# Attention keys of two batches in one product of 512 columns, and the context transposed four batches ahead

## The diff under test

Context of 256 columns is now transposed four batches ahead, and kept transposed for four batches. Keys are made once for each pair of batches, 12 products of 512 columns, of which a step makes the six of one half of the channels. ScalarE then evicts 512 columns at once, and GpSimd makes their low part. The keys of the 257th rows of all 64 batches come from four plain float32 products in the first phase, are split by VectorE there, and are copied into the last column of the keys, once for each pair. The diff, cut to its core:

```diff
                                   AX.X, ALU.add).then_inc(made_dve, 1)
                 dve.wait_ge(in_v, 96)
                 dve.wait_ge(tailT_ok, 1)
-                whole = ((at.wk, wk), (at.wv, wv), (at.tailT, tailT))
+                whole = ((at.wk, wk), (at.wv, wv))
                 for part, x in whole:
                     high_part(dve, part[:, 0], x[:]).then_inc(high_ok, 1)
-                dve.wait_ge(high_ok, 3)
+                dve.wait_ge(high_ok, 2)
                 for part, x in whole:
                     low_part(dve, part[:, 1], x[:], part[:, 0]).then_inc(low_ok, 1)
                 dve.wait_ge(vtail_ps, 1)
+                dve.tensor_tensor(ktail[:], pV[:, 2 * P:2 * P + DC * B].rearrange("p (c b) -> p c b", c=DC),
+                                  at.bk[:, :].unsqueeze(2).broadcast_to((P, DC, B)), ALU.add).then_inc(ktail_ok, 1)
+                dve.wait_ge(ktail_ok, 1)
+                high_part(dve, at.ktail[:, 0], ktail[:]).then_inc(ktail_ok, 1)
+                dve.wait_ge(ktail_ok, 2)
+                low_part(dve, at.ktail[:, 1], ktail[:], at.ktail[:, 0]).then_inc(ktail_ok, 1)
                 dve.tensor_tensor(at.vtailT[:], pV[:, P:P + DC * B].rearrange("p (c b) -> p c b", c=DC),
                                   at.bvT[:, :].unsqueeze(2).broadcast_to((P, DC, B)), ALU.add).then_inc(vtail_ok, 1)
 
...
                 ins.then_inc(tailT_ps, 1)
                 pe.wait_ge(tailT_ok, 1)
                 pe.wait_ge(in_v, 96)
-                for c in range(DC):
-                    for e in range(DC):
-                        ins = pe.matmul(pV[:, P + c * B:P + (c + 1) * B], wv[:, e, c * P:(c + 1) * P], tailT[:, e, :],
-                                        start=(e == 0), stop=(e == DC - 1))
+                for n, w in enumerate((wv, wk)):
+                    for c in range(DC):
+                        for e in range(DC):
+                            ins = pe.matmul(pV[:, (n + 1) * P + c * B:(n + 1) * P + (c + 1) * B],
+                                            w[:, e, c * P:(c + 1) * P], tailT[:, e, :],
+                                            start=(e == 0), stop=(e == DC - 1))
                 ins.then_inc(vtail_ps, 1)
                 pe.wait_ge(id_ok, 1)
                 for i in range(4):
...
         rows = sb("ctx_rows", [P, NBUF, KC * D])
-        ctxT = sb("ctxT", [P, 2, 2, DC, SW])
-        k_in = sb("kT_in", [P, 2, DC, S])
-        kT = sb("kT", [P, 2, 2, DC, SW])
+        ctxT = sb("ctxT", [P, 2, 2, DC, 2, KC * P])
+        k_in = sb("kT_in", [P, DC, 2, KC * P])
+        kT = sb("kT", [P, 2, 2, DC, 2, SW])
...
             step(0, 0, 0)
             for j in range(1, BT + 1):
                 step(j, j, 0)
-            with eng.Fori(1, NT - 1) as t:
+            with eng.Fori(1, NT - 2) as t:
                 for j in range(1, BT + 1):
                     step(t * BT + j, j, t)
-            for j in range(1, BT):
-                step((NT - 1) * BT + j, j, NT - 1)
+            for t in (NT - 2, NT - 1):
+                for j in range(1, BT + 1 if t < NT - 1 else BT):
+                    step(t * BT + j, j, t)
             last()
+
+        def pair(j, t):
+
...
                             at.qmask[:, :].unsqueeze(1).unsqueeze(3).broadcast_to((P, DC, HG, L)), ALU.mult)
                     ins.then_inc(qbd_ok, 1)
 
-                def keys_low(k, i):
-                    for c in range(DC):
-                        pool.wait_ge(k_ok, 2 * k + c + 1)
-                        low_part(pool, kT[:, i, 1, c, 0:S], k_in[:, i, c, :], kT[:, i, 0, c, 0:S]
-                                 ).then_inc(klow_ok, 1)
-
-                def low(k, i):
+                def keys_low(n, i, c):
+                    pool.wait_ge(k_ok, 2 * n + c + 1)
+                    low_part(pool, kT[:, i, 1, c, :, 0:KC * P], k_in[:, c], kT[:, i, 0, c, :, 0:KC * P]
+                             ).then_inc(klow_ok, 1)
+
+                def low(k, r):
                     pool.wait_ge(high_ok, k + 1)
-                    low_part(pool, ctxT[:, i, 1, :, 0:KC * P], ctx_in[:, i, :, :], ctxT[:, i, 0, :, 0:KC * P]
+                    i, e = r // 2, r % 2
+                    low_part(pool, ctxT[:, i, 1, :, e, :], ctx_in[:, e, :, :], ctxT[:, i, 0, :, e, :]
                              ).then_inc(low_ok, 1)
 
                 def lane_spread(k, i):
...
                 def step(k, j, t):
                     if not isinstance(k, int) or k > 0:
                         lane_spread(k - 1, (j - 1) % 2)
-                    if not isinstance(k, int) or k + 1 < B:
+                    if exists(k + 1):
                         wait(pool, s_ps, 2 * k)
                         spread_q(k + 1, (j + 1) % 2)
-                    if not isinstance(k, int) or k + 2 < B:
-                        low(k + 2, j % 2)
-                    if not isinstance(k, int) or k + 1 < B:
-                        keys_low(k + 1, (j + 1) % 2)
-                low(0, 0)
+                    if exists(k + 4):
+                        low(k + 4, j % BT)
+                    if exists(2 * pair(j, t) + 2):
+                        keys_low(pair(j, t) + 1, (j // 2 + 1) % 2, j % 2)
                 spread_q(0, 0)
-                low(1, 1)
-                keys_low(0, 0)
+                for k in range(4):
+                    low(k, k)
+                for c in range(DC):
+                    keys_low(0, 0, c)
                 steps(pool, step, lambda: lane_spread(B - 1, 1))
 
             @block.scalar
             def _(act):
-                def keys(k, i, c):
-                    act.wait_ge(k_ps, 2 * k + c + 1)
-                    act.activation(k_in[:, i, c, :], pX[1 + c][:, 0:S], ACT.Identity, bias=at.bk[:, c:c + 1])
-                    act.activation(kT[:, i, 0, c, 0:S].bitcast(F32R), pX[1 + c][:, 0:S], ACT.Identity,
+                def keys(n, i, c):
+                    act.wait_ge(k_ps, 2 * n + c + 1)
+                    wait(act, klow_ok, 2 * n + c - 1)
+                    x = pX[1 + c][:, :].rearrange("p (e s) -> p e s", e=2)
+                    act.activation(k_in[:, c], x, ACT.Identity, bias=at.bk[:, c:c + 1])
+                    act.activation(kT[:, i, 0, c, :, 0:KC * P].bitcast(F32R), x, ACT.Identity,
                                    bias=at.bk[:, c:c + 1]).then_inc(k_ok, 1)
 
                 def ctx_t(k, i):
                     act.wait_ge(ctxT_ps, k + 1)
+                    wait(act, low_ok, k - 1)
                     act.activation(ctx_in[:, i, :, :], pX[0][:, :].rearrange("p (c s) -> p c s", c=DC), ACT.Copy
                                    ).then_inc(ctxT_ok, 1)
 
...
                                        accum_out=rsum[:, i, g:g + 1]).then_inc(p_ok, 1)
 
                 def step(k, j, t):
-                    more = not (isinstance(k, int) and k == B - 1)
                     if not isinstance(k, int) or k > 0:
                         wait(act, lanes_ok, 2 * (k - 1))
                     exponentials(k, j % 2, 0)
-                    if not isinstance(k, int) or k + 2 < B:
-                        ctx_t(k + 2, j % 2)
-                    if more:
-                        keys(k + 1, (j + 1) % 2, 0)
+                    if exists(k + 4):
+                        ctx_t(k + 4, j % 2)
+                    if exists(2 * pair(j, t) + 2):
+                        keys(pair(j, t) + 1, (j // 2 + 1) % 2, j % 2)
                     exponentials(k, j % 2, 1)
-                    if more:
-                        keys(k + 1, (j + 1) % 2, 1)
-                ctx_t(0, 0)
-                ctx_t(1, 1)
-                keys(0, 0, 0)
-                keys(0, 0, 1)
+                for k in range(4):
+                    ctx_t(k, k % 2)
+                for c in range(DC):
+                    keys(0, 0, c)
                 steps(act, step, lambda: None)
 
             @block.vector
             def _(dve):
-                def tail(k, i):
-                    dve.tensor_copy(ctxT[:, i, :, :, S - 1:S].bitcast(F32R), at.tailT[:, :, :, ds(k, 1)]).then_inc(tail_ok, 1)
-
-                def high(k, i):
+                def tail(n, i):
+                    dve.tensor_copy(kT[:, i, :, :, :, S - 1:S].rearrange("p w c e o -> p (w c) (e o)").bitcast(F32R),
+                                    at.ktail[:, :, :, ds(2 * n, 2)].rearrange("p w c b -> p (w c) b")
+                                    ).then_inc(tail_ok, 1)
+
+                def high(k, r):
                     dve.wait_ge(ctxT_ok, k + 1)
-                    high_part(dve, ctxT[:, i, 0, :, 0:KC * P], ctx_in[:, i, :, :]).then_inc(high_ok, 1)
+                    high_part(dve, ctxT[:, r // 2, 0, :, r % 2, :], ctx_in[:, r % 2, :, :]).then_inc(high_ok, 1)
 
                 def values(k, vi):
                     dve.wait_ge(v_ps, k + 1)
...
-                    ahead = not isinstance(k, int) or k + 2 < B
-                    if ahead:
-                        tail(k + 2, j % 2)
+                    if j % 2 == 0 and exists(2 * pair(j, t) + 2):
```

(106 more changed lines are left out.)

## The computation

```python
# x: 64 batches x 32 tokens x 256; ctx: 64 x 257 x 256; 16 heads of 16
x = x + xattn(layernorm(x), ctx)     # the change is here
x = x + mamba(layernorm(x))          # inner width 2048, 32 heads of 64, 8 groups, state 64
x = x + bitlinear_ffn(layernorm(x))  # hidden width 1024

def xattn(queries, ctx):
    q = heads(queries @ Wq + bq)
    k = heads(ctx @ Wk + bk)         # 257 keys for each of 64 batches
    v = heads(ctx @ Wv + bv)
    w = softmax(q @ k.T * 16 ** -0.5)
    return merge(w @ v) @ Wo + bo
```

## The kernel as it stood

| | before |
|---|---|
| median of 3 runs | 1254.33 us |
| profiled execution | 1254.85 us |
| span of its records | 1253.1 us |
| TensorE (PE) busy | 1115.2 us, 89% |
| VectorE (DVE) busy | 923.6 us, 74% |
| ScalarE (ACT) busy | 679.2 us, 54% |
| GpSimd (POOL) busy | 633.4 us, 51% |
| attention phase | about 58 to 510 us |

### Its profile

The page is one execution under the profiler, slowest core; times in us unless marked ns, Lnnn a source line. Parts: engine busy times, 40 slices in busy tenths (PEclk is TensorE's granted clock), DMA queues, the critical chain, the costliest instruction groups (busy, mean ns, idle before and its releaser), DMA issues. The chain is left out here.

```text
span 1253.1 us, 28893 instructions
## 1 busy us (share of the span) xinstructions
PE 1115.2 (89%) x9868; PEld 945.2 (75%) x9868; DVE 923.6 (74%) x2260; ACT 679.2 (54%) x1586; POOL 633.4 (51%) x722
## 2 busy tenths in 40 slices
PE   4499999999999999559999999999999999997465
PEld 4388888888888888348878788787888878776254
DVE  6656776776767677577777878777888778774897
ACT  5465555555555555436466553655636466551376
POOL 3466666666666666354628254371834628262200
PEclk9699999999999999679999999999999999998599
DMA  7211121111111110100000000000000000001001
GB/s 180 68 53 57 47 67 46 55 46 55 50 58 60 49 33 1 68 0 1 1 0 0 0 0 1 0 0 0 0 0 0 0 0 0 0 2 43 12 33 34
DMA packets 32547, 35.14 MB, mean 28 GB/s; under 512 B 13504, under 2 KB 22144, under 8 KB 32256
## 3 DMA queue, kind: packets, MB, share of 16 engines
q1 hardware_dynamic: 32512, 34.69, 9.0%
HBM read 31.54 MB, written 3.15 MB: 28 GB/s over the span
## 5 line engine op out<-in xcount | busy, mean ns | idle before, releaser
L1294 DVE SCALAR_TENSOR_TENSOR xc<-m_pC,conv_w,xc 128x248 f32<-128x248 f32 (+2 forms) x480 | 186.9, 457 | 46.2 <-ACT xc L1090 46.2
L613 ACT ACTIVATE prob<-a_pS,nmax 128x257 f32<-128x257 f32 x256 | 119.3, 472 | 183.0 <-DVE nmax L652 157.4
L1418 PE MATMUL m_pC<-m_xrT,w_in 128*128 128x256 f32 x768 | 188.5, 389 | 15.1 <-DVE cpre L1294 12.6
L1418 PEld LDWEIGHTS m_pC<-m_xrT,w_in 128*128 128x128 f32 x768 | 143.8, 192 | 49.6 <-DVE cpre L1294 13.0
L989 POOL TENSOR_TENSOR wt<-gm,dec 128x512 f32<-128x512 f32 x64 | 90.1, 1412 | 94.1 <-DVE gm L1302 94.1
L65 POOL TENSOR_TENSOR kT<-kT_in,kT 128x257 fp32r<-128x257 f32 x128 | 88.8, 694 | 78.9 <-ACT kT L601 78.9
L65 POOL TENSOR_TENSOR ctxT<-ctxT_in,ctxT 128x512 fp32r<-128x512 f32 x64 | 76.1, 1188 | 94.2 <-DVE ctxT L60 94.2
L1090 ACT ACTIVATE xc<-m_pC,conv_b,conv_w 128x256 f32<-128x256 f32 x160 | 81.2, 559 | 77.1 <-PE m_pC L1418 77.1
L1035 POOL TENSOR_TENSOR sz<-gg,sz 128x512 f32<-128x512 f32 x64 | 91.8, 1435 | 56.9 <-DVE gg L1317 56.9
L652 DVE TENSOR_REDUCE nmax<-a_pS 128x2 f32<-128x514 f32 x128 | 88.6, 692 | 39.7 <-PE a_pS L802 38.1
L1436 PE MATMUL m_pZ<-m_xrTs,wz 128*128 128x256 f32 x768 | 110.3, 293 | 0.0
(11 more groups left out here) (213 smaller groups left out, 2459.4 us busy)
## 6 DMA issues: line engine op xcount, KB each, us to landing
ctx_rows<-in_ctx SPq DMA_DIRECT2D x64, 256.0 KB, 2.6
w_in<-in_in_w SPq DMA_DIRECT2D x8, 388.0 KB, 3.3
x_all<-in_x SPq DMA_DIRECT2D x4, 512.0 KB, 5.8
w<-in_w SPq DMA_DIRECT2D x2, 1024.0 KB, 11.2
w_out<-in_out_w SPq DMA_DIRECT2D x4, 512.0 KB, 3.8
sz<-in_in_w SPq DMA_DIRECT2D x2, 1024.0 KB, 5.9
out<-f_y SPq DMA_DIRECT2D x16, 128.0 KB, 1.7
w1T_dram<-w1T SPq DMA_DIRECT2D x1, 512.0 KB, 2.7
```

The source lines that it names most:

```text
L613: act.activation(prob[:, i, g, 0:S], pS[:, half, 0:S], ACT.Exp, bias=nmax[:, i, c, half:half + 1], accum_out=rsum[:, i, g:g + 1]).then_inc ...
L1294: ins = stt(out, new, conv_w[:, j, TAPS - 1 - k:TAPS - k], out, ALU.mult, ALU.add)
L1418: ins = pe.matmul(out, sh.w_in[:, c, col:col + P], xrT[:, c, :], start=(c == 0), stop=(c == DC - 1))
```

## A guess before measuring

TensorE was taken as the bound where the change acts. 1254 us minus 18 for the key products plus 4 for the start gave a forecast of 1240 us, between 1232 and 1249.

## On the chip

Change in run time: +0.39%.

The change made the kernel slower: 1260.31 us, the median of 6 runs (1259.02 to 1261.88), against 1254.62 us, the median of 6 runs of the kernel before (1251.34 to 1255.79). The medians differ by 5.7 us; the ratio, which is taken between runs made side by side, is 1.0039 with a 95% interval of 1.0025 to 1.0054, 4.9 us (3.1 to 6.8). The profiled execution has a span of 1260.1 us.

The account below looks back on a forecast made before the run.

Parts of the forecast that it names:

- TensorE bounds the steady steps: Between 150 and 250 us TensorE is busy all the time; VectorE, ScalarE and GpSimd 70, 58 and 64 of 100 us.
- Waits for the low parts: Keys wait for GpSimd's low parts of both batches; 0.5 us in each of 62 steps would lose 31 us, giving 1271 us.
- the cost of one key product, 134 ns: Twelve 258-column key products of one batch hold TensorE from 302.17 to 303.78 us, 134 ns apiece, 3.22 us for two batches.
- the 27 ns above the columns' own time: A 258-column key product needs 107.5 ns at 2.4 GHz; the 27 ns more were put down to the weight load.
- The estimate for the 512-column product, 220 ns: Merged key products at 220 ns apiece: 2.64 us for a pair of batches, 0.58 us less; at 240 ns, 10 us in all.
- The prediction's check at half clock: At the start, twelve 258-column products take about 2.7 us, near 225 ns against 215 for columns alone, so most is hidden.
- 18 us forecast: Saving on key products in the full stage, where 31 of 32 pairs are made: 18 us less.
- the prediction counted 4 us: Loss at the start: two more transposes with ScalarE rounds, and two batches' keys at half clock; mostly moved work, 4 us.

## Review

### Why the prediction was wrong

The forecast was 1240 us, 14 us less; the kernel took 1260.3 us, 5.7 us more than before.

**That TensorE bounds the steady steps was right, before and after.** It is busy 100 of 100 us between 150 and 250 us before the change and 99.91 after. Waits for the low parts, which the prediction named as the strongest danger (0.5 us in each step, 31 us), do not occur. With the parts for keys and values held in bfloat16 and the number of products the same, the kernel fell to 1247.6 us, so shorter products would have shown in the time; 384 products for the keys by 15 ns and 768 for the values by 10 ns make 13.4 us, and it is 12.7 us under the kernel after.

**The step that failed is the cost of one key product, 134 ns.** It was read by dividing the time of a whole group, 1.61 us, by its twelve products. Inside the group the products follow each other by 120 ns; 0.08 to 0.09 us more pass at its first and at its last product. The first of these is no cost at all: the transpose just before it is shorter by the same 0.08 us. The last is paid once, where TensorE goes on to another kind of product. The change has as many groups as before, one in each step, so it could save nothing of either. The prediction took the 27 ns above the columns' own time for a weight load that wider products would hide; half of it was these ends. What it could save was 2 x 120 - 230 = 10 ns for two products, not 48. The estimate for the 512-column product, 220 ns, was near the 230 ns measured; it was the term it was subtracted from that was wrong. Measured in place, a group went from 1.61 to 1.58 us, and it was 1.58 us as well when the 512-column products were split again into 256-column ones (the whole kernel: 1260.2 us). So the 0.03 us come with the two columns that a 258-column product lost when the 257th row was taken out (118 instead of 120 ns apart), and the merge itself brought nothing. The prediction's check at half clock did not help: it read twelve products as about 2.7 us and 225 ns apiece, where they take 2.78 us (232 ns by the same division), again with the ends of the group in it.

Of 18 us forecast, steps 1 to 60 gave 0.96 us by the traces. Shorter groups in 59 steps make about 1.8 us; in the same stretch TensorE now stood idle for 0.8 us, 0.44 us of it between 75 and 100 us, where it had not been idle before.

The Trainium skill, "TensorE: Matmul & The Clock Gate", section "Wait — 56ns, not 53.3ns?", gives 215.7 ns from start to start of products of 512 columns at the full clock. The traces agree for bfloat16: 215 ns in the last phase and 215 ns with the keys' parts in bfloat16. For float32r these runs measured 229 to 232 ns, and 120 ns for 256 columns.

**The main cause of the loss is the start of attention, and that its work is given back only in part at the end.** Two more transposes, and the keys of two batches instead of one, now stand ahead of the first step, in part at half clock (the granted clock is 0.50, 1.2 GHz, up to about 71.5 us; the twelve products of the first keys last from 67.44 to 72.22 us, 4.78 us, where those of one batch took 2.78 us before). The first scores begin at 73.73 instead of 68.08 us, 5.65 us later, where the prediction counted 4 us because most of the work is only moved. The two added transposes with their rounds through ScalarE are 3.73 us of it (62.97 to 66.70 us), and the second batch's keys 2.0 us. Putting just that work into the kernel before raised it by 3.3 us (1.4 to 5.2); its last step began 5.4 us later. Nor is it a matter of order: with the first pair made batch by batch the first scores came 5.4 us sooner after the first transpose, and the kernel still took 1260.4 us: TensorE had to make the rest before step 1, which began only 0.4 us sooner.

The prediction said that most of this work is only moved, and that is true, but moved work is paid at the front and counts as saved only where TensorE is the bound. It comes off the last four steps. The transposes that are gone from steps 60 and 61 gave back 0.96 us. The keys gone from step 62 are 1.61 us of products, and gave back 0.26 us (the delay is 3.73 us at step 62 and 3.47 us at step 63, 503.32 against 499.85), because TensorE then waits there for the copy of the transposed weights (probabilities):

```profile
499.66 0.43 PE L844 MATMUL a_pO<-probT,v 128*32 128x64 f32 x16 [1.08 <-DVE probT L677]
```

So 5.65 - 0.96 - 0.96 - 0.26 = 3.47 us are left at the last step, and these are the change's. The 3.3 us measured with the added start alone are near that only by chance, for that kernel gives no work back at its end.

The rest of the 5.7 us is not shown to come from the change. In the profiled execution the delay grows to 4.36 us at the last projection, because TensorE is at half clock earlier: four transposes at 509.09 us take 1.12 us, a group that in the kernel before (505.36 us) still took 0.66 us. But the kernel with the keys split again has the same last step (503.33 us) and keeps the full clock longer; its last projection begins at 514.48 us, only 2.76 us later than before. So that loss belongs to an execution. In feed-forward 1.67 us more are lost in a stretch at half clock, between 1200.95 and 1256.38 us. All five profiled kernels that hold the change have such a stretch between 1200 and 1220 us (granted clock 0.83 over 10 us); the kernel before, with and without the added start, has 1.00 there, and with it falls to 0.60 from 1245 us on. Whether the change brings it about, by when the work arrives there, or chance does, no run tests.

### What to carry to other kernels

Before a term is built on the cost of one instruction, look inside the group: take starts within it, keep its first and last apart, and see whether the neighbour's time makes good for them, for merging or widening changes only what lies inside. Where one engine is the bound, working further ahead adds to the front all that it brings forward, and returns it at the end only as far as that engine is still the bound there; price both ends, not their balance. A change to the prologue is tested by putting it into the old kernel, since moving it about in the new one can leave its work in front of the first full step.

### What the runs showed of the hardware

At the full granted clock a float32r product with its own weight load follows the last by 229 to 232 ns at 512 columns, 118 to 120 ns at 256 and 112 ns at 128, where bfloat16 has 211 to 215 and 107 to 109 ns; zeros as operands make no difference (232 ns). So in float32r going from 256 to 128 columns saves 7%, and from 256 to 512 costs the double less about 10 ns.

The last product ahead of the weighted values (tile 128*32) cost TensorE 0.09 to 0.1 us more, in bfloat16 as well (0.31 us in place of 0.215); ahead of the projection (tile 128*128) it cost nothing (1.50 us for twelve products against 1.60). The first float32r product after a group of transposes held TensorE for 0.08 to 0.09 us more and the transpose before it for 0.08 us less, so together they took what they take elsewhere; in bfloat16 neither differed.
